# Row scatters issued one at a time in two attention stages, and sum-and-maximum passes that start from a constant

### Which function is being tuned?

```python
x = x + L0_attn(layernorm(x))      # softmax attention with rotary embedding, then a relu MLP
x = x + L0_ffn(layernorm(x))       # 16 experts, top 2 of softmax, weighted sum
x = x + L1_attn(layernorm(x))
x = x + L1_ffn(layernorm(x))       # 8 experts, top 2, gelu

# inside L1_attn
std_logits = einsum('bhqd,bhkd->bhqk', q, k) * scale
incidence  = einsum('bqhp,bkhp->bhqk', read_lines, J_write)
bias   = incidence * decays ** (q_pos - k_pos) * (q_pos > k_pos) * bias_scale
logits = where(k_pos > q_pos, -inf, std_logits + bias)
out    = einsum('bhqk,bhkd->bqhd', softmax(logits), v) @ w_out.T + b_out
```

### What was edited?

In the first attention the rows for the scatters get a second buffer. The scatters of a batch are no longer issued in one run of 8 two turns after it, but three turns after it, each behind a given unit of scores of the running turn (the last turn takes another batch two turns after it as well). In the second attention the 8 scatters of a batch are set one by one between GpSimd's other steps of a turn, and in the last two turns behind units of scores. The second attention's sum-and-maximum passes all begin from the constant LEAST, in the order 0 to 3 and with no waits on the maxima of the lower tiles; one more VectorE operation for each group of 4 heads then joins MD with M.

```diff
--- before.py
+++ after.py
@@ -122,7 +122,7 @@
 
         for tag in ("L0", "L1"):
             common[f"{tag}_loads"] = ctx.enter_context(nc.semaphore(f"{tag}_loads"))
-            common[f"{tag}_put"] = [ctx.enter_context(nc.semaphore(f"{tag}_put{u}")) for u in range(1 if tag == "L0" else 2)]
+            common[f"{tag}_put"] = [ctx.enter_context(nc.semaphore(f"{tag}_put{u}")) for u in range(2)]
             common[f"{tag}_scattered"] = [ctx.enter_context(nc.semaphore(f"{tag}_scattered{u}")) for u in range(4)]
         for name in ("loaded", "made"):
             common[name] = ctx.enter_context(nc.semaphore(name))
@@ -887,6 +887,13 @@
             pool.wait_ge(roped_in, 16)
             pool.wait_ge(weights, block_weights)
 
+            def put_behind(b, ns, i):
+
+                for n in ns:
+                    unit = 12 + n + (11 if b == i - 2 else 0)
+                    pool.wait_ge(*turn(scored, i, 2 * unit))
+                    r.put_row(pool, b, n)
+
             def run(i, tail, n1, n2, routed, prev):
                 if n1:
                     rest_of(pool, i + 1, 0)
@@ -898,17 +905,27 @@
                     norm_root(pool, tail_c, tail_norm, i - 1, 0)
                     norm_shift(pool, tail_c, tail_norm, i - 1, 0)
                     bias_more(i - 1)
+                if i >= 3:
+                    put_behind(i - 3, range(6), i)
                 if n2:
                     norm_root(pool, c, norm, i + 2, 0)
                     norm_shift(pool, c, norm, i + 2, 0)
+                if i >= 3:
+                    put_behind(i - 3, [6], i)
+                if n2:
                     bias_tokens(i + 2)
+                if i >= 3:
+                    put_behind(i - 3, [7], i)
+                if n2:
                     norm_root(pool, c, norm, i + 2, 1)
                     norm_shift(pool, c, norm, i + 2, 1)
-                if routed:
-                    r.put_rows(pool, i - 2)
+                if i == B - 1:
+                    put_behind(i - 2, range(4), i)
                 if tail:
                     add_up(i - 1)
                     r.root(pool, i - 1)
+                if i == B - 1:
+                    put_behind(i - 2, range(4, CH * T), i)
                 if n2:
                     spin(pool, i + 2, 0)
 
@@ -1196,7 +1213,7 @@
                         if tail and u == 29:
                             route_measure(i - 1)
                         if tail and u == 31:
-                            r.scale(dve, i - 1, range(0, 2), opening=not routed)
+                            r.scale(dve, i - 1, range(0, 2), opening=(i - 1 < 2))
                         if routed and u == 1:
                             r.scale(dve, i - 2, range(2, T))
                         if n2 and u == 18:
@@ -1542,7 +1559,7 @@
         passed = sig("passed", 8)
         logit, inc_decayed, diag = sig("logit", 4 * H), sig("inc_decayed", H), sig("diag", T * H)
         maxed = sig("maxed", 3 * H, 2)
-        mturned = sig("mturned", NQ)
+        mjoined, mturned = sig("mjoined", NQ), sig("mturned", NQ)
         mhigh, mlow, mset = sig("mhigh", NQ), sig("mlow", NQ), sig("mset", NQ)
         scored, exped = sig("scored", UQ * NQ, UQ + 1), sig("exped", UQ * NQ)
         pv, pvcopied, pvturned, inv = sig("pv", NQ), sig("pvcopied", NQ), sig("pvturned", NQ), sig("inv", NQ)
@@ -1863,9 +1880,11 @@
                 if not first:
                     if not second:
                         norm_root(pool, c, norm, i, 0)
-                    put(i - 4, range(CH * T))
+                    put(i - 4, [1])
                     rest_of(i, 0)
+                    put(i - 4, [2])
                     rest_of(i, 1)
+                    put(i - 4, [3])
                     low_of(i, 0)
                     low_of(i, 1)
                 if first:
@@ -1874,9 +1893,13 @@
                     low_of(i, 0)
                     low_of(i, 1)
                     return
+                put(i - 4, [4])
                 products(pool, i, 0)
+                put(i - 4, [5])
                 products(pool, i, 1)
+                put(i - 4, [6])
                 refine(pool, i)
+                put(i - 4, [7])
 
                 if i >= 2:
                     r.root(pool, i - 2)
@@ -1885,7 +1908,14 @@
                 for n in range(1, 5):
                     line_rest(pool, i, n)
                     line_low(pool, i, n - 1)
+                put(i - 3, [0])
                 line_low(pool, i, 4)
+
+            def put_behind(i, ns, turn_of, first):
+
+                for n in ns:
+                    pool.wait_ge(*turn(scored, turn_of, first + n))
+                    r.put_row(pool, i, n)
 
             prep(0, first=True)
             r.constants(pool, r_made)
@@ -1898,11 +1928,11 @@
                 bias_tokens(i - 2)
                 prep(i)
             bias_tokens(B - 2)
-            put(B - 4, range(CH * T))
+            put_behind(B - 4, range(1, CH * T), B - 2, 2 * UQ)
             r.table_constants(pool)
             bias_tokens(B - 1)
             r.root(pool, B - 2)
-            put(B - 3, range(CH * T))
+            put_behind(B - 3, range(CH * T), B - 1, 2 * UQ)
             put(B - 2, range(4))
             r.root(pool, B - 1)
             put(B - 2, range(4, CH * T))
@@ -2165,17 +2195,18 @@
                 dve.wait_ge(*turn(inc_decayed, i, h + 1))
 
                 dve.wait_ge(*turn(scored, i, UQ * (g - 1)))
-                for t in (0, 3, 1, 2):
+                for t in range(T):
                     ts = slice(t * P, (t + 1) * P)
-                    if t:
-                        dve.wait_ge(*turn(maxed, i, 3 * h + (0, 2, 3, 1)[t]))
                     dve.tensor_tensor_reduce(SD[:, g % 2, h % QUAD, t, :], DIAG[:, ts], inc[:, ts], 1.0,
-                                             M[:, t, h:h + 1] if t else LEAST, ALU.add, ALU.max, MD[:, t, h:h + 1]
+                                             LEAST, ALU.add, ALU.max, MD[:, t, h:h + 1]
                                              ).then_inc(sem(diag), 1)
 
             def join(i, g):
                 hs = slice(QUAD * g, QUAD * g + QUAD)
                 dve.wait_ge(*turn(diag, i, T * QUAD * (g + 1)))
+                dve.wait_ge(*turn(maxed, i, 3 * QUAD * (g + 1)))
+                dve.tensor_tensor(MD[:, 1:T, hs], MD[:, 1:T, hs], M[:, 1:T, hs], ALU.max).then_inc(sem(mjoined), 1)
+                dve.wait_ge(*turn(mjoined, i, g + 1))
                 dve.wait_ge(*turn(mturned, i, g))
                 dve.tensor_scalar(parted[:, :, 0:QUAD], MD[:, :, hs], -1.0, None, ALU.mult).then_inc(sem(mhigh), 1)
                 dve.wait_ge(*turn(mhigh, i, g + 1))
```

### What did one profiled run look like?

How to read it: one execution, slowest core, us unless ns; L and a number is a source line. 1 busy time by engine, 2 the same in 40 slices (tenths; PEclk the granted TensorE clock), 3 DMA queues, 4 the chain that set the end, 5 groups by cost and what they waited for, 6 DMA issues and landing times. The chain is left out here.

```text
span 1721.3 us, 38302 instructions
## 1 busy us (share of the span) xinstructions
PE 1436.0 (83%) x11726; PEld 955.6 (56%) x11726; DVE 1237.4 (72%) x4218; ACT 934.4 (54%) x1914; POOL 694.0 (40%) x812
## 2 busy tenths in 40 slices
PE   3899999999999945999248989898898987838993
PEld 1224333443333335999126667676776765628993
DVE  5777888888886544555578697888989796635555
ACT  2477777777775712665235555556555553305561
POOL 3123443534422334555225344535454460234552
PEclk8799999999998977999669999999999999968997
DMA  6211111111111061222453444444344453042225
GB/s 159 73 43 61 47 55 47 51 59 51 55 48 41 14 233 51 73 72 64 138 171 122 131 143 138 132 137 143 117 136 140 136 151 115 14 135 62 71 73 165
DMA packets 122424, 166.42 MB, mean 97 GB/s; under 512 B 21490, under 2 KB 96018, under 8 KB 121586
## 3 DMA queue, kind: packets, MB, share of 16 engines
q1 hardware_dynamic: 113330, 145.69, 29.2%
q0 software_dynamic: 8896, 18.30, 3.2%
HBM read 116.04 MB, written 47.60 MB: 95 GB/s over the span
## 5 line engine op out<-in xcount | busy, mean ns | idle before, releaser
L1124 DVE TENSOR_REDUCE a_M<-a_F 128x1 f32<-128x512 f32 x512 | 325.3, 682 | 87.5 <-PE a_F L1318 85.4
L1025 ACT ACTIVATE L_W<-a_ST 128x512 f32<-128x512 f32 x512 | 276.8, 595 | 89.5 <-PE a_ST L1359 88.8
L2042 ACT ACTIVATE L_W<-c_ST 128x1024 f32<-128x1024 f32 x160 | 163.0, 1019 | 175.4 <-PE c_ST L2432 129.2
L2654 ACT ACTIVATE L_hT<-L_P,L_W1s 128x128 f32<-128x128 f32 x600 | 171.4, 367 | 143.1 <-PE L_P L2735 110.9
L2640 POOL DMA_INDIRECT L_yd<-L_ys,L_di x150 | 163.5, 1090 | 151.2 <-DVE L_ys L2686 147.4
L489 POOL DMA_INDIRECT L_xd<-L_XN,L_place_i x128 | 124.6, 973 | 144.4 <-issue 93.5
L1359 PE MATMUL a_ST<-L_W 74*128 74x512 bf16 x512 | 167.0, 390 | 14.2 <-ACT L_W L1025 7.5
L1318 PE MATMUL a_F<-L_W 72*128 72x512 bf16 x512 | 165.0, 398 | 7.9 <-DVE a_M L1124 7.1
L2726 PE MATMUL L_P<-L_xT,L_W1s 128*128 128x128 f32 x1200 | 161.1, 278 | 0.0
L2735 PE MATMUL L_P<-L_W,L_hT 128*128 x1200 | 159.2, 276 | 0.1
L2431 PE MATMUL c_ST<-ident,c_SD 128*128 128x128 f32 x512 | 147.5, 288 | 13.5 <-ACT L_W L2042 13.5
(11 more groups left out here) (430 smaller groups left out, 3090.5 us busy)
## 6 DMA issues: line engine op xcount, KB each, us to landing
c_QS<-c_q SPq DMA_DIRECT2D x32, 504.0 KB
c_QS<-c_rd SPq DMA_DIRECT2D x32, 378.0 KB
L_xg<-L_xd SPq DMA_DIRECT2D x150, 64.5 KB
L_W<-a_q SPq DMA_DIRECT2D x32, 288.0 KB
L_W<-a_k SPq DMA_DIRECT2D x96, 96.0 KB
L_W<-c_k SPq DMA_DIRECT2D x96, 96.0 KB
L_W<-in_L_w SPq DMA_DIRECT2D x8, 1024.0 KB, 12.9
c_QI<-c_r SPq DMA_DIRECT2D x32, 216.0 KB
```

What stands on the lines that cost most here:

```text
L1025: act.activation(PT[:, j, kk, :], ST[:, kk, :], ACT.Exp).then_inc(sem(exped), 1)
L1124: dve.tensor_reduce(M[:, t, h:h + 1], FB[n % BANKS][:, :], AX_X, ALU.max).then_inc(sem(maxed), 1)
L2042: act.activation(PT[:, j, :, :], ST[:, :, :], ACT.Exp).then_inc(sem(exped), 1)
L2654: act.activation(hT[:, n % 2, f, :], PS[2 + 2 * (n % 2) + f // 2][:, (f % 2) * P:(f % 2 + 1) * P], func, bias=W1s[:, n % WB, F + f:F + f + ...
```

### How fast was the old version?

| | |
|---|---|
| time, median of 3 runs | 1717.89 us (1709.72 to 1718.39) |
| profiled execution | 1723.04 us, its span 1721.3 us |
| TensorE busy | 1436.0 us (83%) |
| VectorE busy | 1237.4 us (72%) |
| ScalarE busy | 934.4 us (54%) |
| GpSimd busy | 694.0 us (40%) |

### What happened to the run time?

Change in run time: -0.61%.

| | before | changed | ratio (95% interval) |
|---|---|---|---|
| first comparison, median us (22 runs each) | 1721.45 | 1710.82 | 0.9939 (0.9917 to 0.9961) |
| repeat, median us (12 runs of the changed kernel, 35 of before) | 1724.9 | 1713.21 | 0.9932 (0.9906 to 0.9958) |

The change takes 0.6 to 0.7% off, 10.6 and 11.7 us between the medians. One of the 22 executions of the changed kernel took 3570.93 us, far off all others; the median hardly feels it. The forecast was 1705 for 1717.9, that is 12.9 us or 0.75%.

What follows compares the result with a forecast made beforehand. It took TensorE as nearly full in the first attention, and VectorE and TensorE as taking turns at being last in the second. 1717.9 - 10 (passes) - 3 (scatters) = 1705 us, 8 times in 10 within 1692 to 1718.

Steps and rivals of the forecast that it cites:

- 10 us for the shorter sum-and-maximum passes: Second attention: 24.6 us off VectorE less 6.4 us for joins, net 18 us, of which 10 us leaves the path.
- 3 us for the single scatters: Both attentions together: residual parts no longer held back in the second, a VectorE wait spared in the first; 3 us.
- The passes bound TensorE in the second attention: Second attention: TensorE's diagonal products wait 41.2 us for VectorE's passes of the head before, which must free the DIAG bank.
- The join was put at 0.2 us: Second attention: 32 small VectorE operations on 128x12, one per group, estimated at 0.2 us each, 6.4 us added.
- the share that was assumed: Second attention: a bit over half of VectorE's net 18 us, 10 us, leaves the path, as other limits rule between waits.
- The first attention had little to give: First attention: TensorE is busy 306.6 us of 320, so at most 13.4 us are to be had.
- GpSimd has slack: Both attentions: GpSimd has slack, one reason to give the scatter changes only 3 us together.
- The second attention's single scatters were expected to help: Second attention: scatters let out singly no longer hold back the residual parts by some 8 us in one piece.
- The residual parts: Second attention: work held back by some 8 us in one piece by the run of scatters, freed by single ones.
- The strongest way to the other side: Scatters between GpSimd's line steps delay the stacks about 4 us in each of five turns, ending at 1725 us; slower 0.08.

### Why was the prediction right in its total, and where its steps missed?

The forecast was 13 us less, a sum of 10 us for the shorter sum-and-maximum passes of the second attention and 3 us for the single scatters. The changed kernel took 0.6 to 0.7% less than before (ratio 0.9939, interval 0.9917 to 0.9961), 10.6 us between the medians. The main causes are two, about alike by their ratios: shorter sum-and-maximum passes in the second attention, and the scatters of the first attention no longer standing ahead of an addition on GpSimd. A loss by the second attention's scatters eats part of it. Done alone, the shorter passes with the join gave a ratio of 0.9954 (0.9927 to 0.9981), the first attention's scatters with their second buffer 0.9956 (0.9924 to 0.9988), and the second attention's scatters 1.0039 (1.0010 to 1.0067). At equal clock (levels of a fit of the single executions' times against their mean granted clock) these are 5.7 us and 9.6 us gained and 4.4 us lost, together the 10.9 us that the whole change gained on the same scale. That sum fits better than it should: with the scatters of both attentions single and the old passes the kernel gained 2.6 us (ratio 0.9994, 0.9953 to 1.0034) and not 5.2, so the passes gave 5.7 us alone and 8.3 us on top of the scatters. Each of these differences is known to about 1 us.

- **The passes bound TensorE in the second attention.** This step was right. The matmuls into the DIAG bank waited 41.2 us for the passes of the head before, and 35.6 us with the passes and join alone; two other traces with the old passes have 43.2 and 43.3 us, the changed kernel's 36.6. The pass that begins from a column takes 345 ns, the one from a constant 284, both in the mean. With the constant but the old order and the old waits on the maxima kept, the kernel was as fast (0.9951 beside 0.9954), so it is the length of the pass and not the waits taken out of it.
- **The join was put at 0.2 us.** This term was mis-sized. The join took 172 ns in the median but 389 ns in the mean from 900 to 1512 us and up to 1032 ns; at that mean 32 of them cost 12.4 us, not 6.4. About half of what the passes saved on VectorE went back into the join: the saving is 384 x 61 ns = 23.4 us, the net 11.0 us and not 18. Of this, half reached the end where the passes were changed alone (5.7 us), which is about the share that was assumed; on top of the scatters it was more (8.3 us).
- **The first attention had little to give.** This step failed. The forecast read from TensorE being busy 306.6 us of 320 that at most 13.4 us were to be had, and gave little of that to the scatters. The window is 320 us of a stage of 545, in which TensorE was idle 22.9 us, and busy time at half clock can shrink too, so the 13.4 us were no bound. With its scatters single the first attention took 535.6 us for 544.6, and TensorE was idle in it for 16.5 us. The eight scatters stood ahead of GpSimd's addition into X, which began 10 us after its input was ready; VectorE's statistics wait for the addition, and stood 4.9 us in 4 waits; the row maxima behind them came late to TensorE (4.3 us in 9 waits, then 0.2 us in one). Four turns in a row became alike at 68.4 us, where they had taken 69.3 to 72.5. About 7 us of the gain, summed over five turns, are there at full clock; two turns had 6.8 us of half clock each before and none now, but a trace with the same waits has these two at full clock too, so that part is not shown to be the scatters'. The scatters were also issued a turn later and from a second buffer, and no run parts these from the single issue. The rows that show the hold-up are an idle time of VectorE put down to "issue" ahead of L348. They are in the trace of before, and the forecast did not use them; "GpSimd has slack" held on average (126 us busy of 320) and not at that place in its order.
- **The second attention's single scatters were expected to help.** This step had the wrong sign. They cost 0.39% (0.10 to 0.67%). The residual parts were not what mattered: TensorE's wait for the stacks' transfers stayed at 9 us. What took the time is not settled. What the traces show is VectorE's copy and scaling of the rows to be scattered, held while GpSimd works through an unbroken run of scatter, line part and addition: a 128x8 copy of 170 ns took up to 2.62 us, and the two kinds of operation 6.2 us more in all beside the kernel with only the first attention's scatters single, 3.9 us more in the changed kernel beside before. TensorE's wait for the passes did not grow by it, though (43.3 us beside 43.2); more of the stage lay at half clock (39.6 us beside 23.9). The strongest way to the other side that the forecast named, a loss by the single scatters between the line steps, did happen, smaller than the gains, and not by the delay to the stacks that it assumed.
- **The misses cancelled.** The 3 us set down for the scatters came near the total (2.6 us with the old passes, 5.2 with the new) only because +9.6 and -4.4 us stand behind it, which is luck, and the 10 us for the passes were 5.7 to 8.3 us. A total of 13 for 10.9 us looks better than its terms were.

The Trainium skill, "Advanced Engine Details and Errata", section VectorE Performance Modes, says that VectorE's second SBUF port is shared with GpSimd, so that GpSimd's instructions and VectorE's two-port ones block each other; its table of the modes asks, beside a condition on the shapes, for source and destination in SBUF, as the copy and the scaling of the rows have them. No run here shows in which mode they ran. The traces agree in the main: the copy within SBUF went from 170 ns to 2.62 us beside GpSimd's work, while the passes that read PSUM stayed at 281 to 285 ns in the mean; one copy begun while a scatter was being issued was not held (170 ns). By "GPSIMD Engine Reference", section Key points, operations with two SBUF inputs contend too; the join has two, and its 163 to 1032 ns fit that.

### What carries over to other kernels?

Look at what stands behind a burst on an in-order queue, not only at how busy its engine is: moving eight scatters from ahead of one addition gave as much as the arithmetic change (ratios of 0.9956 and 0.9954). When an engine's idle time is put down to "issue" ahead of an operation that reads another engine's result, look up that other engine's timeline. And when work is spread over an engine that shares something with the bounding one, check where each piece lands: here, with a single scatter of 1 us ahead of the GpSimd steps beside which VectorE's SBUF-only copy ran, that copy took up to 2.62 us, where it took at most 1.84 us in the traces without that scatter.

### What did the runs show of the hardware that had not been expected?

- The sum-and-maximum pass costs 61 ns more (345 for 284) when its starting value is a column in SBUF instead of a constant, means in both cases; 128x128 elements in both.
- Small SBUF-only operations of VectorE have no fixed price beside a busy GpSimd: 163 to 1032 ns for a 128x12 maximum of two tensors, 162 to 2623 ns for a 128x8 copy. An indirect DMA being issued by GpSimd is part of what they wait out: a 128x256 scaling begun 0.23 us into one took 2.91 us instead of 0.40, until that DMA's issue and the two GpSimd operations behind it were over.
- The granted clock of TensorE fell to 1.2 GHz, half of its upper level, in stretches that differ from trace to trace. In turns 1 to 6 of the first attention, counted from 0, the trace of before has 13.6 us of them and that with only the passes changed 3.4 us; the three with the first attention's scatters single have none. TensorE's waits for the row maxima (from 200 to 560 us) were 4.3 and 4.5 us in the first two and 0.2 us in the three, so it fits that the waits bring the clock down, but it is not shown. In single executions of one kernel the time follows the mean clock: the changed kernel took 1700.4 us at 0.929 and 1725.0 us at 0.914.
